# A third unit of layer 2 split with its product in PSUM, and a chunk's two sums made by one VectorE instruction

### Which function is being tuned?

```python
h = x                                             # (b, 39, 16)
for i, (W, b) in enumerate(...):                  # three layers, 128 channels each
    z = einsum('bfd,bgd->bfgd', x, h)             # products of fields and hidden channels
    cur = relu(einsum('bfgd,fgl->bld', z, W) + b)
    if i != n - 1:
        h = cur[:, :64]                           # hidden of the next layer
        direct = cur[:, 64:]
    else:
        direct = cur
    outs.append(direct)
z = concatenate(outs, axis=1).sum(-1)             # (b, 256): summed over the 16 components
y = relu(relu([z, dense] @ W_top1 + b1) @ W_top2 + b2) @ W_top3
```

### Which lines change?

In layer 2 the units are `HNDSNDSSDNN` in place of `HNNSDNSDSNN`: three D units, three S and four N in place of two, three and five, in another order. The direct channels of layers 0 and 1 (two buffers) and of layer 2 (one buffer, between them) now lie in one tensor, and the sums of a chunk are made by one reduction of two neighbouring buffers, in place of two reductions. In the last chunk they stay two.

```diff
-KINDS = {1: "NSDSNSDSNN", 0: "SDSN", 2: "HNNSDNSDSNN"}
+KINDS = {1: "NSDSNSDSNN", 0: "SDSN", 2: "HNDSNDSSDNN"}
...
-        direct01 = sb("direct01", [P, 2, COLS])
-        direct2 = sb("direct2", [P, COLS])
-        sums = sb("sums", [P, 2, BATCH])
+        direct = sb("direct", [P, 3, COLS])
+        direct01 = [direct[:, 0], direct[:, 2]]
+        direct2 = direct[:, 1]
+
+        sums = sb("sums", [P, CHUNKS // 2, 4, CHUNK_B])
+        sums01, sums2 = sums[:, :, 0::3], sums[:, :, 1:3]
...
-            def sum_components(k, c, src, summed):
-                cols = slice(c * CHUNK_B, (c + 1) * CHUNK_B)
-                nc.vector.tensor_reduce(
-                    out=sums[:, k, cols], in_=src.rearrange("p (b d) -> p b d", d=DIM),
-                    axis=AX.X, op=ALU.add).then_inc(summed, 1)
-
-            def sum_layers01(c):
+            def sum_components(c, k0, k1):
+
+                at = k0 if c % 2 == 0 else k0 + 1
+                return nc.vector.tensor_reduce(
+                    out=sums[:, c // 2, at:at + k1 - k0], in_=direct[:, k0:k1].rearrange("p k (b d) -> p k b d", d=DIM),
+                    axis=AX.X, op=ALU.add)
+
+            def sum_chunk(c):
                 dve.wait_ge(drained[1], c + 1)
-                sum_components(0, c, direct01[:, c % 2], summed01)
-
-            def sum_layer2(c):
                 dve.wait_ge(drained[2], c + 1)
-                sum_components(1, c, direct2[:], summed2)
+                sum_components(c, c % 2, c % 2 + 2).then_inc(summed, 1)
...
                         if s.c >= 1:
-                            sum_layers01(s.c - 1)
-                            sum_layer2(s.c - 1)
+                            sum_chunk(s.c - 1)
...
             for m in range(TOP1 // P):
-                top1(m, wt1_sb[:, 1], sums[:, 1], stop=True).then_inc(top1_done, 1)
+                top1(m, wt1_sb[:, 1], sums2, stop=True).then_inc(top1_done, 1)
```

More of the change, by code:

```diff
@@ L273, in build @@
         drained = [sem(f"layer{layer}_drained") for layer in range(3)]
-        summed01 = sem("summed01")
-        summed2 = sem("summed2")
+        summed = sem("summed")
+        last_summed01 = sem("last_summed01")
         top1_done = sem("top1_done")
@@ L526, in finish_layer0 @@
                 if c >= 2:
-                    act.wait_ge(summed01, c - 1)
-                to_direct(0, direct01[0:HIDDEN, c % 2], src)
+                    act.wait_ge(summed, c - 1)
+                to_direct(0, direct01[c % 2][0:HIDDEN], src)
             def finish_layer1(s):
@@ L534, in finish_layer1 @@
                 to_hidden(1, hidden2, src)
-                to_direct(1, direct01[HIDDEN:P, s.u], src)
+                to_direct(1, direct01[s.u][HIDDEN:P], src)
             def finish_layer2(s):
@@ L539, in finish_layer2 @@
                 if s.c >= 1:
-                    act.wait_ge(summed2, s.c)
-                relu(direct2[:], acc_of(2, s)[:], cin_b_sb[:, 2:3]).then_inc(drained[2], 1)
+                    act.wait_ge(summed, s.c)
+                relu(direct2, acc_of(2, s)[:], cin_b_sb[:, 2:3]).then_inc(drained[2], 1)
             x_to_psum(0)
@@ L623, in low_part, with sum_last_layers01, sum_last_layer2 @@
                     z_hi[at, HI.slot(s.c, unit), 0:unit.n].bitcast(F32), ALU.subtract).then_inc(zp_split, 1)
-            def sum_components(k, c, src, summed):
-                cols = slice(c * CHUNK_B, (c + 1) * CHUNK_B)
-                nc.vector.tensor_reduce(
-                    out=sums[:, k, cols], in_=src.rearrange("p (b d) -> p b d", d=DIM),
-                    axis=AX.X, op=ALU.add).then_inc(summed, 1)
-            def sum_layers01(c):
+            def sum_components(c, k0, k1):
[4 more added lines that the diff above has]
+            def sum_chunk(c):
                 dve.wait_ge(drained[1], c + 1)
-                sum_components(0, c, direct01[:, c % 2], summed01)
-            def sum_layer2(c):
                 dve.wait_ge(drained[2], c + 1)
-                sum_components(1, c, direct2[:], summed2)
+                sum_components(c, c % 2, c % 2 + 2).then_inc(summed, 1)
+            def sum_last_layers01():
+                dve.wait_ge(drained[1], CHUNKS)
+                k = 2 * LAST.u
+                sum_components(LAST.c, k, k + 1).then_inc(last_summed01, 1)
+            def sum_last_layer2():
+                dve.wait_ge(drained[2], CHUNKS)
+                sum_components(LAST.c, 1, 2).then_inc(summed, 1)
             def products(s, units):
@@ L669, in products @@
                     if s is LAST and unit is LAYER[2][SUMS_OF_LAST]:
-                        sum_layers01(s.c)
+                        sum_last_layers01()
             dve.wait_ge(x_in_psum, 1)
@@ L684, in _ @@
                 products(s, s.units())
-            sum_layer2(LAST.c)
+            sum_last_layer2()
         @block.tensor
@@ L762, in _ @@
                     if s is LAST and unit is LAYER[2][LAST_SUMS0]:
-                        pe.wait_ge(summed01, CHUNKS)
+                        pe.wait_ge(last_summed01, 1)
                         for m in range(TOP1 // P // 2):
-                            top1(m, wt1_sb[:, 0], sums[:, 0])
+                            top1(m, wt1_sb[:, 0], sums01)
             half_of_layer2(LAST)
             for m in range(TOP1 // P // 2, TOP1 // P):
-                top1(m, wt1_sb[:, 0], sums[:, 0])
-            pe.wait_ge(summed2, CHUNKS)
+                top1(m, wt1_sb[:, 0], sums01)
+            pe.wait_ge(summed, CHUNKS)
             for m in range(TOP1 // P):
-                top1(m, wt1_sb[:, 1], sums[:, 1], stop=True).then_inc(top1_done, 1)
+                top1(m, wt1_sb[:, 1], sums2, stop=True).then_inc(top1_done, 1)
             for m in range(TOP2 // P):
```

### What does the profiler show before the change?

How to read it: one execution, slowest core, us unless ns; L and a number is a source line. 1 busy time by engine, 2 the same in 40 slices (tenths; PEclk the granted TensorE clock), 3 DMA queues, 4 the chain that set the end, 5 groups by cost and what they waited for, 6 DMA issues and landing times.

```text
span 639.5 us, 6292 instructions
## 1 busy us (share of the span) xinstructions
PE 598.6 (94%) x1990; PEld 368.2 (58%) x1990; DVE 546.4 (85%) x526; ACT 329.2 (51%) x382; POOL 493.7 (77%) x307
## 2 busy tenths in 40 slices
PE   0177899999999999999999999999999999999998
PEld 0034556665666666665756666666656666666453
DVE  2246899999999999999999999999999999999530
ACT  4133555556556545555555566455555555554213
POOL 6765789998989898888989898888889884656230
PEclk9988899999999999999999999999999999999899
DMA  6589997989899899789797979788997969902000
GB/s 233 131 232 254 246 253 181 231 196 256 205 245 211 244 233 290 178 234 204 203 230 191 232 193 239 171 226 171 267 195 199 240 167 225 207 8 71 0 1 0
DMA packets 59881, 122.97 MB, mean 192 GB/s; under 512 B 40024, under 2 KB 43096, under 8 KB 47597
## 3 DMA queue, kind: packets, MB, share of 16 engines
q1 hardware_dynamic: 53748, 117.67, 73.0%
q0 software_dynamic: 5120, 1.29, 1.9%
q10 hardware_dynamic: 980, 3.63, 1.6%
HBM read 120.58 MB, written 1.97 MB: 192 GB/s over the span
## 4 chain that ended last, share of the span: by engine, by line
PE 86%; DMA 5%; SPq 3%; POOL 2%; issue 1%; ACT 1%; DVE 1%; ACTq 0%
PE acc L697 81%; DMA pair_x<-x_scratch 4%; PE acc L725 3%; POOL looked_up L312 1%; SPq L399 1%; PE zp L779 1%; SPq L363 1%; ACT z_hi L510 1%; DVE z L612 1%; PE spare L739 1%; DVE whole L612 0%; PE x_psum L739 0%; PE acc L739 0%; PE hidden L739 0%; DMA bases_sb<-in_bases 0%
## 5 line engine op out<-in xcount | busy, mean ns | idle before, releaser
L323 POOL TENSOR_TENSOR z_lo<-z,z_hi 128x1024 fp32r<-128x1024 f32 x142 | 339.9, 2395 | 84.5 <-ACT z_hi L510 82.1
L697 PE MATMUL acc<-whole,w_whole 128*128 128x512 f32 (+1 forms) x542 | 254.3, 604 | 0.0
L510 ACT ACTIVATE z_hi<-z 128x1024 fp32r<-128x1024 f32 x142 | 150.4, 1059 | 189.3 <-DVE z L612 152.0
L312 POOL DMA_INDIRECT looked_up<-in_table,rows_all x160 | 153.1, 957 | 33.0 <-issue 25.4
L697 PE MATMUL acc<-z_hi,w_hi 128*128 128x512 f32 (+1 forms) x442 | 170.5, 467 | 2.4 <-ACT z_hi L510 2.4
L612 DVE TENSOR_TENSOR whole<-field_x,hidden 128x1024 f32<-128x1024 f32 x144 | 163.7, 1155 | 10.3 <-ACT hidden L488 5.6
L697 PEld LDWEIGHTS acc<-whole,w_whole 128*128 128x128 f32 (+1 forms) x542 | 102.6, 192 | 106.5 <-issue 100.2
L697 PE MATMUL acc<-z_lo,w_hi 128*128 128x512 f32 (+1 forms) x442 | 139.7, 397 | 4.3 <-DVE z_lo L621 4.1
L697 PE MATMUL acc<-z_hi,w_lo 128*128 128x512 f32 (+1 forms) x442 | 138.2, 394 | 0.0
L612 DVE TENSOR_TENSOR z<-field_x,hidden 128x1024 f32<-128x1024 f32 x112 | 135.9, 1214 | 0.0
L697 PEld LDWEIGHTS acc<-z_hi,w_hi 128*128 128x128 f32 (+1 forms) x442 | 84.0, 190 | 53.0 <-issue 34.4
(11 more groups left out here) (46 smaller groups left out, 143.4 us busy)
## 6 DMA issues: line engine op xcount, KB each, us to landing
field_x<-x_scratch SPq DMA_DIRECT2D x80, 512.0 KB, 10.0
field_x<-x_scratch SPq DMA_DIRECT2D x160, 256.0 KB, 11.9
pair_x<-x_scratch SPq DMA_DIRECT2D x15, 1170.0 KB
pair_x<-x_scratch SPq DMA_DIRECT2D x17, 468.0 KB
pair_x<-x_scratch SPq DMA_DIRECT2D x16, 234.0 KB
field_x<-in_w ACTq DMA_DIRECT2D x2, 1280.0 KB, 9.3
looked_up<-in_table,rows_all POOLq DMA_INDIRECT x160, 8.2
x_scratch<-looked_up SPq DMA_DIRECT2D x32, 40.0 KB, 11.7
```

Of the source, the lines that this page charges most:

```text
L312: pool.indirect_dma_start(looked_up[0:n, u, j], None, table, bass.IndirectOffsetOnAxis(ap=rows_all[0:n, at:at + 1], axis=0),).then_inc((ga ...
L323: nc.gpsimd.tensor_tensor(z_lo[at, LO.slot(s.c, unit), 0:unit.n], z[at, Z.slot(s.c, unit), 0:unit.n], z_hi[at, HI.slot(s.c, unit), 0:unit. ...
L510: nc.scalar.activation(z_hi[at, slot, 0:unit.n], src, ACT.Copy).then_inc(hi_ready, 1)
L697: done = nc.tensor.matmul(dst, w[at, k], v[at, k], start=start and k == 0, stop=stop and k == unit.n - 1)
```

### How long did it take before?

| | |
|---|---|
| time, median of 3 runs | 637.13 us (636.8 to 637.63) |
| the profiled execution: its time, its span | 641.3 us, 639.5 us |
| TensorE (PE) busy | 598.6 us, 94% |
| VectorE (DVE) busy | 546.4 us, 85% |
| GpSimd (POOL) busy | 493.7 us, 77% |
| ScalarE (ACT) busy | 329.2 us, 51% |
| DMA, mean over the span | 192 GB/s |
| mean granted clock of TensorE | 0.987 of full speed |

### What was predicted before the run?

TensorE was taken to bound every step; 2.1 us of added waiting for GpSimd's low part less 0.35 us saved gave about 1.75 us a step, 26 us in 15 steps, hence 663 us, range 649 to 671.

### Did it help?

Run time went up by 5.0%.

The changed kernel took 670.66 us (median of 4 runs, 669.36 to 671.82) against 637.20 us before: ratio 1.0501, 95% interval 1.0475 to 1.0527, which is 33.5 us slower. The forecast was 663 us with a range of 649 to 671 us.

A forecast was written before the change was run, and what follows sets the result against it.

The forecast's parts named there:

- TensorE bounds every step: Kernel before: TensorE busy throughout a 36 us stretch at full clock, with VectorE 1.5 us and GpSimd 4.5 us left.
- VectorE, with one more low part, just stays below TensorE's 35.3 us: VectorE, per step: one more low part adds about 1.15 us, yet it stays just below TensorE's 35.3 us.
- GpSimd starts the first low part at about 326.5 in place of 325.39, and the second is there at 332.4: Neighbouring S units of layer 2: GpSimd starts one VectorE instruction later, then takes 2.39 + 0.96 + 2.39 us.
- TensorE waits 2.2 us in place of 0.1: Second neighbouring S unit of layer 2: TensorE wants its low part at 330.15 and waits about 2.2 us, before about 0.1.
- Net 1.75 us a step: Whole step: 2.1 us of added wait less 0.35 us saved, about 1.75 us, 26 us in 15 steps.
- A saving of 5.6 us over 16 steps from the cheaper split unit: TensorE, layer 2: one whole unit per step made a split one saves about 0.35 us a step, 5.6 us over 16.
- The merged sums save perhaps 0.1 us: VectorE's sums: merging saves perhaps 0.1 us of the 1.27 us that two sums take.
- The last step pays nothing: Last step: extra matmuls of the MLP delay TensorE, so the added wait costs nothing there.

### Why was the prediction right, and by how much it was short?

The main cause of the slowdown is the order of the units, not the new work. A step is one chunk's work. An S unit is one whose low part GpSimd makes, a D unit one whose low part VectorE makes, an N unit goes through TensorE whole; the H product is VectorE's first product of layer 2, and all times within a step are counted from it. The change puts two S units side by side in layer 2. GpSimd needs 2.39 us for each low part and starts the second 3.51 us after the first, while TensorE gets through one such unit in 1.38 us. TensorE therefore sat idle 1.65 us in each of the 13 steps with gathers (1.25 us in the two after them, 0.7 us in the last), and a step grew from 35.30 to 37.24 us. Of the 3.51 us, 2.39 us are the low part itself; the 0.95 us gather that GpSimd issues between them fills the rest, but in the steps without gathers it is still 3.14 us, because ScalarE drains layer 0 before it makes the second unit's high part. Four variants of the units, with the length of a step with gathers, show the effect of the order:

| layer 2 | no two S side by side | two S side by side |
|---|---|---|
| two D units | 35.3 us (the kernel before) | 36.75 us |
| three D units | 35.7 us | 37.24 us (the change) |

Side by side costs 1.45 to 1.55 us a step whichever way; the kernels with a third D are 0.4 to 0.5 us longer, but they also differ in where the S units stand. As whole kernels: with three D units and the S units kept apart the kernel took 643.46 us, with two D and the S side by side 662.30 us, where the kernel before took 639.79 us; the change itself took 670.66 us against 637.20 us. Moving the gather behind the second low part and ScalarE's drain behind the second high part, with the order of the change kept, gave 651.64 us.

- "TensorE bounds every step" of the kernel before: right. It was busy 36.00 of 36 us there, and 34.35 us after the change.
- "VectorE, with one more low part, just stays below TensorE's 35.3 us": right. With three D units and the S units apart, the last steps took 35.3 us and VectorE still waited 0.28 us in each before its H product.
- "GpSimd starts the first low part at about 326.5 in place of 325.39, and the second is there at 332.4", 15.4 us after the H product: right, 9.51 us and 15.41 us after it were measured. VectorE makes the low part of the new D unit ahead of the first S product, which is the 1.15 us of delay.
- "TensorE waits 2.2 us in place of 0.1": the pass was late by 1.82 us (2.28 us in place of 0.46 between two passes). TensorE came to the unit 0.44 us later than forecast (12.62 us after the H product in place of 12.17), since it had first halted for 0.37 us in all at the two D units ahead of it, where VectorE's low part came just in time, and for 0.08 us for this unit's own high part; these halts only shorten the long wait and cost nothing here.
- "Net 1.75 us a step", a wait longer by 2.1 us less the 0.35 us that the cheaper unit saves: 1.94 us measured. The mis-sized term is the wait. The long one was 1.82 us in place of 2.2, but the small halts around it, which the forecast put at nothing, add 0.66 us: 0.37 us at the two D units ahead, 0.18 us at the second S unit's high part and 0.11 us behind the long wait. The kernel before had 0.2 us of them at its last S unit, where the forecast took 0.1. 1.82 + 0.66 - 0.20 - 0.34 = 1.94 us. Counted along the chain it is the same: 0.56 us (the low-part pass of the last S unit, 15.46 in place of 14.90 us after the H product) and 1.38 us (the D unit that now comes behind it).
- "A saving of 5.6 us over 16 steps from the cheaper split unit": the 0.34 us a step are there, but halts eat them. With the S units apart, the halts of about 0.18 us at three D units (0.53 us) take up the 0.34 us and the 0.2 us of the old halt, and a step takes 35.3 us as before. That kernel was 0.6% slower than the one before all the same, since in the steps with gathers its late last S unit makes a low part of the next layer 1 late (0.34 us).
- The clock was missed. After two of the 13 waits of 1.65 us TensorE was granted 1.2 GHz, its passes started 0.85 us apart in place of 0.46, and the step took 38.8 us in place of 37.24: 3.1 us in the profiled execution.
- "The merged sums save perhaps 0.1 us": 1.21 us in place of 1.27 us, spent waiting in front of the H product. With the sums alone the kernel took 639.33 us against 639.79 us, no difference (95% interval of the ratio 0.9978 to 1.0023).
- "The last step pays nothing": right, and more. By the trace the 15 steps add up to 31.5 us (560.9 us in place of 529.4), against 26 us forecast, and from the last H product to the end the changed kernel takes 0.7 us less. The medians differ by 33.5 us; the time is 7.7 us above the forecast and 0.3 us below the upper end of the range, so the range held only just. The 2 to 3 us between trace and medians were not traced to a cause; the profiled execution of the kernel before took 641.3 us against a median of 637.2 us.

### What carries over to other kernels?

When an engine off the critical path serves units in a fixed order, its mean load says little; it was 77% busy before. Compare how long it takes for two neighbouring units (with whatever it does between them) with how long the bound engine takes for one, counted from the last point where the engines are tied together. Deal the slow helper's units evenly, and put its other work, and that of the engine that feeds it, behind the last one of a cluster. A cheaper unit on the bound engine is a gain only if its inputs come early: here an input that came just in time cost about 0.18 us in halts, half of the 0.34 us that the cheaper unit saved.

### What did the runs show of the hardware?

- A wait of 1.65 us of TensorE was followed by a stretch at 1.2 GHz in two of the 13 steps that have it, and not in the other 11. With two D units and the S side by side, none of the 12 waits of 1.33 to 1.38 us was. The one long step of that kernel, the first, is no such case: the granted clock was 0.50 from 72 to 76 us, and its wait for GpSimd began only at 87.4 us. The Trainium skill, "TensorE: Matmul & The Clock Gate", Part 1, says that the gate knows two states only, 1.2 and 2.4 GHz, and that a matmul of 512 columns at the lower one starts 426.7 ns after the one before. The trace agrees: two matmuls in 0.85 us, 0.425 us each. At full clock two took 0.455 us, 0.228 us each, where the page has 215.7 ns.
- A halt of TensorE costs more than the wait. At a D unit the pass that waited for the low part started 0.05 to 0.08 us late, and the pass after it another 0.11 us late (0.57 us apart in place of 0.46). Behind the wait of 1.65 us it was the same 0.11 us (310.14 to 310.71).
